# Putting the second group of scores behind the second q projection in each step of a banded-attention loop

## Chip, cores and metric

The kernel runs on the 8 cores of one Trainium2 chip. Each core takes 2048 of the 16384 tokens and computes its share of one layer alone. The metric is the device time of the slowest core in microseconds; TensorE's clock has two levels, 1.2 and 2.4 GHz, and the profile tells which was granted.

## What is computed

One layer: attention over a band of 17 neighbours, a residual and a layer norm, then a mixture of experts (two of eight, and a shared one), again with residual and layer norm. The change touches only the attention:

```python
def _L0_attn_ref(x, Wq, Wkv, q_g, q_b, k_g, k_b, Wwin, bwin, Wout):
    E = 1024; H = 16; D = E // H; K = 17
    q = _ln(silu(x @ Wq).reshape(B, L, H, D), q_g, q_b)
    kv = silu(x @ Wkv)
    k = _ln(kv[..., :C].reshape(B, L, H, D), k_g, k_b).reshape(B, L, C)
    v = kv[..., C:]
    wp = silu(x @ Wwin + bwin)
    ...
    scores = stack([einsum('blhd,blhd->blh', q, k_pad[:, w:w + L]) for w in range(K)]) * SCALE
    soft_mask = sigmoid((width[..., None] - rel) * sharp[..., None])
    attn = softmax(scores - (1.0 - soft_mask) * 10000.0, axis=-1)
    out = sum(attn[..., w][..., None] * v_pad[:, w:w + L] for w in range(K))
    return silu(out.reshape(B, L, C) @ Wout)
```

## The kernel before

The core's tokens are cut into 19 attention tiles of 112 queries (`TQ`, `NAT`). A loop of 27 steps (`s`, `NS`) is written out once for each engine: TensorE's list in `prog_tensor`, ScalarE's in `prog_scalar`, VectorE's in `prog_vector`, and lists for GpSimd and SyncE, whose queues issue the transfers. Each engine works through its list strictly in the order written, and semaphores tie the lists together. So a step holds pieces of several tiles in different stages: step `s` projects q and k for two of the eight 128-feature columns of a unit of four tiles (`proj`, steps 0 to 19, 448 and 464 tokens wide and 256 and 272 in the last unit), computes the scores of tile `s - 4`, the softmax of tile `s - 5`, and the weighted values of tile `s - 6`. Later steps add the output projection, the residual and norm of a token tile, the router, and pieces of the shared expert (`fill`).

Scores come as a full 112 x 128 product for each head. `scores(i, w)` (L768) makes eight matmuls for eight heads into the two PSUM banks `pS`; group `w = 1` uses the same banks as `w = 0`, so it waits (`a_S`) until ScalarE's `scores_out(i, 0)` (two copies, L1668) has emptied them. SyncE stores each group to DRAM (L507) and gathers the band of 17 out of it (L533). Queued on SyncE behind the second store of a step are the store of the probabilities (L518), a table load (L493), the band gather, the load of the `wide` tile (L546), and stores and loads of x.

`proj` (L671) alternates between the two banks `pP`; ScalarE empties each with a silu in `proj_out` (L1659). On ScalarE `band_tanh` (L1692) turns the softmax's exponent, which VectorE's `softmax_b` (from L1243) waits for. Behind `softmax_b` in VectorE's list is `att_turn_out` (L1193), the copy that frees TensorE's bank for the second turn `att_turn(i, 1)` (L791). `x_square` (L1697) sums squares for the norm, read by VectorE in `norm_x` (L1279). Every fourth step ends with `unit_rstd` on ScalarE: logarithms, exponentials and two table loads (L1600).

Of the kernel before, what the change touches and what calls it, by code (L numbers as in the profile page):

```python
# [62 lines left out]
def outproj_of(s):  # L63

    return TOKTILE_AT.get(s - 7)


def turn_of(s):

    return TOKTILE_AT.get(s - 8)  # L70


def projecting(s):
    return s < 20


def at_tile(s, lag):
    i = s - lag
    return i if 0 <= i < NAT else None
# [10 lines left out]
def fill_steps(s, place):  # L90

    first = sum(sum(v) for k, v in FILL.items() if k < s)
    row = FILL.get(s, (0,) * 5)
    first += sum(row[:place])
    return range(first, first + row[place])
# [30 lines left out]
def build_program():  # L126
# [44 lines left out]
    with contextlib.ExitStack() as st:  # L171
# [242 lines left out]
        def xt(c, col, n):  # L414
            return XT[:, XW * c + col:XW * c + col + n]
# [229 lines left out]
        def prog_tensor(pe):  # L645
# [9 lines left out]
            def bank_free(use):  # L655
                if use >= 2:
                    pe.wait_ge(a_P, use - 1)

            def proj(kind, n):

                u, c = n // 8, n % 8
                use = P_USE[(kind, n)]
                W = WQ if kind == "q" else WK
                col, w = (UT * u + 8, UQ[u]) if kind == "q" else (UT * u, UK[u])
                if u == 0:
                    pe.wait_ge(m_wqk[c // 2], 32)
                if c == 0:
                    pe.wait_ge(m_xT[u], 16)
                bank_free(use)
                for k in range(8):  # L670
                    ins = pe.matmul(pP[use % 2][:, 0:w],  # L671
                                    W[:, 1024 * c + 128 * k:1024 * c + 128 * k + 128],
                                    xt(k, col, w), start=k == 0, stop=k == 7)
                ins.then_inc(p_P, 1)
# [103 lines left out]
            def att_turn(i, w):  # L778
                n = nq(i)
                if w == 0:  # L780
                    pe.wait_ge(m_wide[i % 2], 16 * (i // 2 + 1))
                    mt = turn_of(i + 6 - 1)
                    prev = [m for m in range(NTT) if last_tile(m) + 8 <= i + 5]
                    if prev:
                        pe.wait_ge(a_xt, 2 * len(prev))
                    if i:
                        pe.wait_ge(v_at, 2 * i)
                else:
                    pe.wait_ge(v_at, 2 * i + 1)
                for t in range(8):  # L790
                    ins = pe.transpose(pTb[:, TQ * t:TQ * t + n],  # L791
                                       view(wide[i % 2], 1024 * w + t, [[8, 128]], n),
                                       ident[0:n, 0:n])
                ins.then_inc(p_at, 1)
# [85 lines left out]
            def fill(s, place):  # L880
                for k in fill_steps(s, place):
                    shared(k)
# [24 lines left out]
            for s in range(NS):  # L907
                i4, i6 = at_tile(s, 4), at_tile(s, 6)
                mo, mt = outproj_of(s), turn_of(s)
                pj = projecting(s)  # L910
                if i4 is not None:
                    scores(i4, 0)
                if pj:
                    proj("q", 2 * s)
                fill(s, 0)
                if i4 is not None:
                    scores(i4, 1)
                if pj:
                    proj("q", 2 * s + 1)
                fill(s, 1)  # L920
                if i6 is not None:
                    att_turn(i6, 0)
                if pj:
                    normed(2 * s)
                    proj("k", 2 * s)
                fill(s, 2)
                if i6 is not None:
                    att_turn(i6, 1)
                    att_values(i6, 0)
                if pj:  # L930
                    normed(2 * s + 1)
                    stat_q(2 * s)
                    proj("k", 2 * s + 1)
                if s == 24:
                    ranks(0)
                fill(s, 3)
                if i6 is not None:
                    att_values(i6, 1)
                if pj:
                    stat_q(2 * s + 1)  # L940
                if i4 is not None:
                    values(i4, 0)
                if s < NAT:
                    window(s)
                if pj:
                    stat_k(2 * s)
                if i4 is not None:
                    values(i4, 1)
                if pj:
                    stat_k(2 * s + 1)  # L950
                if mt is not None:
                    x_turn(mt, 0)
                if mo is not None:
                    outproj(mo, 0)
                fill(s, 4)
                if mt is not None:
                    x_turn(mt, 1)
                if mo is not None:
                    outproj(mo, 1)
                if mt is not None:  # L960
                    router(mt)
# [635 lines left out]
        def prog_scalar(a):  # L1597
# [34 lines left out]
            def proj_out(kind, n):  # L1632
                use = P_USE[(kind, n)]
                src = pP[use % 2]
                a.wait_ge(p_P, use + 1)
                if kind == "q":
                    w = UQ[n // 8]
                    if n >= 2:
                        a.wait_ge(p_sq, n - 1)
                    dst = sq[n % 2][:, 0:w]  # L1640
                elif kind == "k":
                    u, c = n // 8, n % 8
                    w = UK[u]
                    if c == 0 and u >= 2:
                        a.wait_ge(p_S, 4 * 4 * (u - 1))
                    dst = kr[u % 2][:, 464 * c:464 * c + w]
                elif kind == "v":
                    i, gi = n // 2, n % 2
                    w = 512
                    if i >= 4:  # L1650
                        a.wait_ge(p_av, 2 * (i - 4) + 2)
                    dst = vr[i % 4][:, 512 * gi:512 * gi + 512]
                else:
                    m, gi = n // 2, n % 2
                    w = 512
                    if m:
                        a.wait_ge(a_sq, m)
                    dst = wbuf[:, 512 * gi:512 * gi + 512]
                a.activation(dst, src[:, 0:w], AF.Silu).then_inc(a_P, 1)  # L1659
# [29 lines left out]
            def band_tanh(i):  # L1689
                n = nq(i)  # L1690
                a.wait_ge(v_L, i + 1)
                a.activation(band[i % 2][0:n, :], band[i % 2][0:n, :], AF.Tanh,  # L1692
                             scale=0.5).then_inc(a_e, 1)
# [36 lines left out]
            for s in range(NS):  # L1730
                i4, i5 = at_tile(s, 4), at_tile(s, 5)
                mo, mt = outproj_of(s), turn_of(s)
                pj = projecting(s)
                if i4 is not None:
                    scores_out(i4, 0)
                if pj:
                    proj_out("q", 2 * s)
                fill(s, 0)
                if i5 is not None:
                    band_tanh(i5)  # L1740
                if i4 is not None:
                    scores_out(i4, 1)
                fill(s, 1)
                if mt is not None:
                    x_square(mt)
                if pj:
                    proj_out("q", 2 * s + 1)
                    proj_out("k", 2 * s)
                fill(s, 2)
                if pj:  # L1750
                    proj_out("k", 2 * s + 1)
                if s == 24:
                    first_weight(0)
                fill(s, 3)
                if i4 is not None:
                    pen_tanh(i4)
                    proj_out("v", 2 * i4)
                if s < NAT:
                    window_out(s)
                if i4 is not None:  # L1760
                    proj_out("v", 2 * i4 + 1)
                if mt is not None:
                    x_turn_out(mt, 0)
                if mo is not None:
                    proj_out("o", 2 * mo)
                fill(s, 4)
                if mt is not None:
                    x_turn_out(mt, 1)
                if mo is not None:
                    proj_out("o", 2 * mo + 1)  # L1770
                if s % 4 == 3 and pj:
                    unit_rstd(s // 4)
# [414 lines left out]
```

## Time and profile before

| | |
|---|---|
| median of 3 runs | 1089.81 us (1086.9 to 1090.73) |
| profiled execution | 1090.03 us |
| span of its slowest core (core 4) | 1088.5 us |
| spans of the 8 cores | 1063.5 to 1088.5 us |
| busy on core 4: TensorE, VectorE, ScalarE, GpSimd | 841.2, 484.1, 366.3, 259.9 us |
| steps 4 to 19 on core 4 | about 69 to 469 us |

The profile shows one execution. A busy engine is not always a bound one: the shares are means over stages with different limits, so the step itself has to be read. An entry in brackets behind an instruction is the idle time of its engine just before it, and what ended that.

### The profile page before, as it was taken

What the parts mean: (1) busy time and instruction counts of PE and PEld (TensorE: products, weight loads), DVE (VectorE), ACT (ScalarE), POOL (GpSimd) and SP (SyncE); (2) the same over time, 40 slices, a digit from 0 to 9 for tenths busy, and PEclk for the clock granted to TensorE, in tenths of its full rate; (3) what the DMA queues carried; (4) which work ended last, traced back from release to release, by engine and by line L of the source; (5) the groups of instructions that cost most, each with busy time, mean ns of one, the idle gap of its engine ahead of it and who ended that gap; (6) DMA issues with size and microseconds to landing.
All of it is one profiled execution on the core that took longest, in us unless ns stands there. A gap on an engine that the chain in (4) does not pass through costs nothing.

```text
span 1088.5 us, 19230 instructions; the slowest of 8 cores (1063.5 to 1088.5 us)
## 1 busy us (share of the span) xinstructions
PE 841.2 (77%) x5783; PEld 449.1 (41%) x5783; DVE 484.1 (44%) x968; ACT 366.3 (34%) x602; POOL 259.9 (24%) x403
## 2 busy tenths in 40 slices
PE   1975887887888687855889998698999975897660
PEld 0543544544554454533444443344555432343220
DVE  1213554565666566553553536222223221336664
ACT  0243334455554434443421231012222221322433
POOL 3011222223222323242200001222222000006773
PEclk9988898899999888877998999899999988998985
DMA  8997666873986678739507138878873978878995
GB/s 163 164 163 143 134 130 138 182 157 114 179 188 150 136 167 203 165 115 175 164 30 175 60 120 276 271 151 121 138 136 105 269 187 313 314 285 268 321 328 218
DMA packets 64755, 196.44 MB, mean 180 GB/s; under 512 B 13556, under 2 KB 27508, under 8 KB 59956
## 3 DMA queue, kind: packets, MB, share of 16 engines
q0 software_dynamic: 18592, 71.31, 37.1%
q1 hardware_dynamic: 46068, 123.91, 35.0%
q8 instruction: 54, 0.88, 0.3%
q14 instruction: 41, 0.34, 0.1%
HBM read 174.14 MB, written 87.38 MB: 240 GB/s over the span
## 4 chain that ended last, share of the span: by engine, by line
PE 47%; DMA 19%; DVE 13%; issue 9%; ACT 6%; POOL 3%; DVEq 1%; SPq 1%; ACTq 0%; POOLq 0%
PE ps L1006 14%; PE ps L682 6%; PE ps L671 5%; DMA ydram<-yb 5%; PE ps L694 5%; DMA xg<-xbdram,toki 4%; PE ps L874 4%; PE ps L866 4%; DVE bden L1244 3%; DMA scdram<-sw 2%; ACT sw L1668 2%; DMA WK<-Wk 2%; DMA XT<-ydram,slots 2%; PE ps L987 2%; DMA yb<-ydram,slots 1%
## 5 line engine op out<-in xcount | busy, mean ns | idle before, releaser
L1006 PE MATMUL ps<-wall,xgT 128*128 x624 | 146.8, 390 | 0.7 <-issue 0.6
L1006 PEld LDWEIGHTS ps<-wall,xgT 128*128 128x128 bf16 x624 | 61.1, 100 | 69.9 <-issue 8.6
L671 PE MATMUL ps<-XT,WQ 128*128 128x448 bf16 (+1 forms) x320 | 71.6, 376 | 17.0 <-DMA WK<-Wk 17.0
L1092 PE MATMUL ps<-SD,hs 128*128 128x512 bf16 x256 | 64.6, 414 | 22.9 <-DVE xs L1565 12.8
L1668 ACT COPY sw<-ps 112x512 f32<-112x512 f32 (+1 forms) x76 | 77.1, 1121 | 12.1 <-PE ps L768 9.1
L1537 DVE TENSOR_TENSOR hb<-sil,ps 128x512 bf16<-128x512 f32 x39 | 26.8, 688 | 120.5 <-ACT sil L1792 120.5
L1006 PE MATMUL ps<-wall,XT 128*128 x264 | 63.6, 401 | 21.5 <-DVE yb L1550 18.5
L866 PE MATMUL ps<-XT,SG 128*128 128x512 bf16 x256 | 68.4, 415 | 14.0 <-DMA SU<-Su 9.1
L682 PE MATMUL ps<-WV,XT 128*128 128x512 bf16 x304 | 78.2, 405 | 0.0
L671 PE MATMUL ps<-XT,WK 128*128 128x464 bf16 (+1 forms) x320 | 73.7, 380 | 0.0
L1792 ACT ACTIVATE sil<-ps 128x512 f32<-128x512 f32 x39 | 23.3, 597 | 146.1 <-PE ps L1006 146.1
L2029 POOL DMA_INDIRECT xg<-xbdram,toki x39 | 37.5, 960 | 142.5 <-PE ps L987 118.7
L1955 POOL TENSOR_SCALAR ust<-ust 128x1 f32<-128x1 f32 x16 | 4.5, 282 | 247.6 <-DVE ust L1279 247.6
L874 PE MATMUL ps<-XT,SU 128*128 128x512 bf16 x256 | 61.6, 384 | 1.8 <-DVE lgall L1300 1.3
L694 PE MATMUL ps<-WO,XT 128*128 128x512 bf16 x256 | 60.2, 379 | 0.0
L1550 DVE TENSOR_SCALAR yb<-ps,probs 128x512 f32<-128x512 f32 x39 | 29.3, 751 | 68.0 <-DMA ydram<-yb 44.1
L791 PE MATMUL ps<-sb_ident,wide 112*128 112x112 bf16 (+1 forms) x304 | 27.5, 241 | 37.9 <-DVE att L1193 37.9
L1659 ACT ACTIVATE kr<-ps 128x464 bf16<-128x464 f32 (+1 forms) x40 | 21.0, 526 | 104.2 <-PE ps L671 104.2
L1659 ACT ACTIVATE vr<-ps 128x512 bf16<-128x512 f32 x38 | 22.7, 597 | 96.4 <-PE ps L682 96.4
L1308 DVE TENSOR_TENSOR hsb<-sil,ps 128x512 bf16<-128x512 f32 x32 | 21.9, 686 | 68.3 <-PE ps L874 65.4
L1716 ACT ACTIVATE sil<-ps 128x512 f32<-128x512 f32 x32 | 19.2, 599 | 98.1 <-PE ps L866 95.3
L1092 PEld LDWEIGHTS ps<-SD,hs 128*128 128x128 bf16 x256 | 26.1, 104 | 61.3 <-issue 37.7
(247 smaller groups left out, 1527.5 us busy)
## 6 DMA issues: line engine op xcount, KB each, us to landing
ydram<-yb SPq DMA_DIRECT2D x39, 512.0 KB, 3.6
scdram<-sw SPq DMA_DIRECT2D x36, 448.0 KB, 6.4
wall<-wgbdram SPq DMA_DIRECT2D x7, 2048.0 KB
xr<-x SPq DMA_DIRECT2D x16, 512.0 KB, 6.4
x1dram<-xr SPq DMA_DIRECT2D x16, 512.0 KB, 5.1
wide<-awdram SPq DMA_DIRECT2D x18, 448.0 KB, 4.9
wgbdram<-Wg POOLq DMA_DIRECT2D x7, 1024.0 KB, 13.0
wgbdram<-Wu POOLq DMA_DIRECT2D x7, 1024.0 KB, 12.9
```

The source lines that it names most:

```text
L671: ins = pe.matmul(pP[use % 2][:, 0:w], W[:, 1024 * c + 128 * k:1024 * c + 128 * k + 128], xt(k, col, w), start=k == 0, stop=k == 7)
L682: ins = pe.matmul(pP[use % 2][:], xt(k, TQ * i, 128), WV[:, 1024 * k + 512 * gi:1024 * k + 512 * gi + 512], start=k == 0, stop=k == 7)
L694: ins = pe.matmul(pP[use % 2][:], xt(k, 128 * m, 128), WO[:, 1024 * k + 512 * gi:1024 * k + 512 * gi + 512], start=k == 0, stop=k == 7)
L866: ins = pe.matmul(g[:], SG[:, 1024 * f + 128 * c: 1024 * f + 128 * c + 128], xt(c, 512 * tb, 512), start=c == 0, stop=c == 7)
L874: ins = pe.matmul(u[:], SU[:, 1024 * f + 128 * c: 1024 * f + 128 * c + 128], xt(c, 512 * tb, 512), start=c == 0, stop=c == 7)
L1006: ins = pe.matmul(out, lhsT, w.bitcast(BF16), start=first, stop=last)
L1092: ins = pe.matmul(b[z][:], hs[:, TOK * c + 128 * m: TOK * c + 128 * m + 128], SD[:, 1024 * c + 512 * z: 1024 * c + 512 * z + 512], start=c ...
L1244: chain(v.reciprocal(b3(bden, n), b3(bden, n)))
L1550: v.tensor_scalar(yb[t % 3][:, 512:1024], pairs[(t + 2) % 3][1][:], probs[:, t:t + 1], None, ALU.mult).then_inc(v_y, 1)
L1659: a.activation(dst, src[:, 0:w], AF.Silu).then_inc(a_P, 1)
L1668: ins = a.copy(view(sw[w], 4 * h, [[1, 4], [8, 128]], n), view(pS[h], 0, [[128, 4], [1, 128]], n))
L2029: q.indirect_dma_start(out=xg[t % 3][:], out_offset=None, in_=xb_dram, in_offset=bass.IndirectOffsetOnAxis(ap=toki[:, t:t + 1], axis=0)).t ...
```

## The change

In each step the second group of scores and its two copies trade places with the second q projection and its silu. TensorE: `proj("q", 2s+1)` now comes before `scores(i4, 1)`. ScalarE: `proj_out("q", 2s+1)` now comes directly behind `band_tanh`, ahead of `scores_out(i4, 1)` and `x_square`. VectorE, GpSimd and SyncE keep their lists. In the steps that no longer project (20 and later) nothing changes.

```diff
@@ prog_tensor @@
                 if pj:
                     proj("q", 2 * s)
                 fill(s, 0)
+                if pj:
+                    proj("q", 2 * s + 1)
                 if i4 is not None:
                     scores(i4, 1)
-                if pj:
-                    proj("q", 2 * s + 1)
                 fill(s, 1)
@@ prog_scalar @@
                 if i5 is not None:
                     band_tanh(i5)
+                if pj:
+                    proj_out("q", 2 * s + 1)
                 if i4 is not None:
                     scores_out(i4, 1)
                 fill(s, 1)
                 if mt is not None:
                     x_square(mt)
                 if pj:
-                    proj_out("q", 2 * s + 1)
                     proj_out("k", 2 * s)
```

## Rows read from the trace of the kernel before

**Rows 1.** The cores: span and mean granted clock

```profile
core 4: 1088.5 us, clock 0.903
```

**Rows 2.** Waits, 69 to 469 us: who waited for whom, total us, times, longest

```profile
DVE lgall L1299 <- PE ps L844: 46.1, 10, 8.3
...
PE ps L768 <- ACT sw L1668: 32.3, 16, 6.5
PE ps L791 <- DVE att L1193: 26.5, 13, 3.0
```

**Rows 3.** The chain that ended last, in one step: start, length (us), what

```profile
216.84 1.49 ACT sw L1668 x2
...
218.66 0.59 ACT sq L1659
...
224.45 0.62 DVE att L1193
```

**Rows 4.** The same step in order of time: start, length, instruction [idle before]

```profile
219.01 0.43 PE L768 MATMUL ps<-kr,qr 64*112 64x128 bf16 x8 [0.73 <-ACT sw L1668]
219.13 0.41 ACT L1692 ACTIVATE band<-band 112x272 f32<-112x272 f32 x1
...
219.37 1.69 PE L671 MATMUL ps<-XT,WQ 128*128 128x448 bf16 x8
...
219.59 2.06 ACT L1668 COPY sw<-ps 112x512 f32<-112x512 f32 x2
...
221.43 1.07 ACT L1697 ACTIVATE wbuf<-xr 128x1024 f32<-128x1024 f32 x1
...
225.21 0.68 PE L791 MATMUL ps<-sb_ident,wide 112*128 112x112 bf16 x8 [1.92 <-DVE att L1193]
225.28 0.32 SPq L533 DMA_DIRECT2D band<-scdram  x1
...
226.09 0.16 DVE L1279 SCALAR_TENSOR_TENSOR ust<-ust 128x1 f32<-128x1 f32 x1 [0.17 <-DVE ust L1277]
```

**Rows 5.** In order of time: the unit's first step from 159.70 us

```profile
168.24 0.68 PE L768 MATMUL ps<-kr,qr 64*112 64x128 bf16 x8 [6.49 <-ACT sw L1668]
...
168.85 3.17 PE L671 MATMUL ps<-XT,WQ 128*128 128x448 bf16 x8
...
173.72 0.62 DVE L1193 COPY att<-ps 128x896 bf16<-128x896 bf16 x1
...
174.76 0.66 PE L791 MATMUL ps<-sb_ident,wide 112*128 112x112 bf16 x8
```

**Rows 6.** In order of time: the unit's first step from 266.28 us

```profile
272.82 0.67 PE L768 MATMUL ps<-kr,qr 64*112 64x128 bf16 x8 [4.49 <-ACT sw L1668]
...
279.39 0.67 PE L791 MATMUL ps<-sb_ident,wide 112*128 112x112 bf16 x8 [0.85 <-DVE att L1193]
```

**Rows 7.** The chain that ended last, in the first unit's step

```profile
84.32 10.95 DMA scdram<-sw
```

**Rows 8.** By step: stretch, length, busy by engine, PEclk, DMA share, GB/s

```profile
120.85:139.44 18.59, 15.41 (x144) 9.32 (x142) 11.84 (x21) 8.18 (x15) 4.34 (x7) 1.00 0.73 155
139.44:159.70 20.26, 17.05 (x143) 9.94 (x142) 8.56 (x17) 8.17 (x15) 1.88 (x2) 0.92 0.74 162
...
187.91:216.23 28.32, 25.02 (x194) 14.28 (x194) 16.15 (x30) 12.54 (x21) 7.24 (x12) 0.82 0.87 183
216.23:241.15 24.92, 20.41 (x195) 12.39 (x192) 15.82 (x30) 12.29 (x21) 6.51 (x10) 1.00 0.74 159
...
345.34:369.63 24.29, 17.32 (x179) 10.90 (x176) 16.13 (x32) 12.24 (x20) 5.87 (x11) 0.97 0.52 143
...
393.46:418.83 25.37, 20.35 (x185) 13.55 (x184) 14.54 (x28) 11.77 (x21) 6.96 (x11) 0.87 0.90 191
...
444.71:468.59 23.88, 19.57 (x176) 12.82 (x173) 14.90 (x32) 11.14 (x19) 6.09 (x11) 0.86 0.46 135
```

**Rows 9.** TensorE in order of time: the narrow step from 393.46 us

```profile
402.22 0.94 PE L791 MATMUL ps<-sb_ident,wide 112*128 112x112 bf16 x8 [2.95 <-DVE att L1193]
```

## What the change is predicted to do

> **What bounds the kernel now.** I read the cores first: core 4 is the slowest, with a span of 1088.5 us at a mean granted clock of 0.903 [rows 1]. The profiled execution took 1090.03 us, 1.5 us more than that span and 0.2 us more than the median of the three runs shown, so I add to it as it stands. The change acts only in steps 4 to 19 of the attention loop, on this core the stretch from 69 to 469 us. There I read the table of waits, then the chain of one step, then that step in order of time, and last the granted clock step by step.
>
> The waits name the place that the change is aimed at. Between 69 and 469 us TensorE stands idle ahead of the second group of scores (L768) for 32.3 us in sixteen steps, because ScalarE still copies the first group out of the same two PSUM banks; and it stands idle ahead of the second turn of the attention weights (L791) for 26.5 us in thirteen, waiting for VectorE's copy of the first turn [rows 2]. The reader should ask which of the two ends last. The chain of the step that begins at 216.23 us answers: it goes from the first scores to ScalarE's two copies (216.84), ScalarE's silu of the first projection (218.66) and, through VectorE's softmax, to its copy of the turn (224.45) [rows 3]. TensorE's second scores and second projection are not on it. In order of time the same is seen [rows 4]: TensorE waits 0.73 us ahead of the second scores at 219.01, works through the second projection, a turn, a normalisation and the first k projection, and waits again, 1.92 us, until 225.21. Whatever is saved at the first wait is lost at the second.
>
> **The change part by part.** *TensorE.* Nothing is added or removed: eight score matmuls, which take about 0.36 us (219.01 to 219.37), change places with eight projection matmuls, which take 1.69 us of records [rows 4]. The second projection then runs straight behind the first, from about 218.28 to 219.97. Its bank was last drained by the output projection of the step before, so its own wait is met. The scores behind it find ScalarE done (its copies end by about 218.9), so the 0.73 us are gone and the first k projection ends that much earlier. But the second turn still needs VectorE's copy that begins at 224.45 [rows 3], and the pause ahead of it grows from 1.92 to 1.92 + 0.73 = 2.65 us. First-order gain of such a step: zero.
>
> *ScalarE.* Behind the tanh of the band at 219.13 it now does the silu of the second projection (0.6 us, as its twin at 218.66 [rows 3]) and only then the second pair of score copies. The tanh, which starts VectorE's softmax, keeps its place, so the chain does not move. The silu can begin at about 220.1, and the copies start at about 220.65 in place of 219.59 [rows 4], some 1.05 us later. Behind them the square of the residual, at 221.43 now, moves by as much to about 223.5 for its end; VectorE first needs it at 226.09 [rows 4], so 2.5 us of VectorE's own work hide it. Without that cover it would cost 1.05 us a step.
>
> *SyncE and the transfers.* The moved copies also release SyncE's second store of scores, which goes out about 1.05 us later. Queued behind it on SyncE are the store of the probabilities, the table load, the band gather (issued at 225.28 [rows 4]), the load of the wide tile, and the stores and loads of x. The probabilities are not ready before VectorE ends its softmax at about 224.2, and by then the late store is out, so only the gather waits longer for its landing. Its reader is the next softmax on VectorE, which now stands idle for 46.1 us in ten such steps, 4.6 us each, ahead of the router's result [rows 2]; that hides 1.05 us. GpSimd's queue is passed by nothing.
>
> *Steps at a unit's start.* Every fourth step ScalarE is late, because it computes reciprocal roots with two table loads ahead of its copies. At 168.24 TensorE has waited 6.49 us, then runs the second projection in 3.17 us, at 1.2 GHz [rows 5]. With the change that projection falls into the wait. The next bound is VectorE's copy at 173.72, 0.62 us long, after which the turn could start at about 174.45 in place of 174.76 [rows 5]: 0.3 us gained. In the step of 272.82 the wait is 4.49 us, but the pause at the second turn is already 0.85 us [rows 6], so there is no gain, and that pause grows to some 2.6 us. In the first such step, and in the step after it, the store of the first scores, 10.95 us from 84.32 us, stands on the chain [rows 7] and TensorE's gain ends in a longer wait behind it: zero.
>
> *The clock.* What is left is the shape of TensorE's idle time: two pauses of 0.73 and 1.92 us become one of 2.65 us. The clock of the steps shows what a pause can do [rows 8]. Eight steps with full-width projections have a pause of 1.8 to 1.9 us ahead of the second turn (the first and the last of them stand in the rows). In four the clock falls to 1.2 GHz behind that pause (20.26 us and 28.32 us among them); in four it stays at 2.4 GHz through it (18.59 us and 24.92 us among them; the last one's 0.97 comes from waits at its very end). In the three narrow steps from 393.46 to 468.59 the pause is some 2.95 us [rows 9], and the mean clock is 0.86 to 0.87 in all three [rows 8]. So 1.9 us: four of eight; 2.95 us: three of three. A pause of 2.65 us lies 0.73/1.03 = 0.7 of the way between them, and I take 0.7 of the four steps that are spared today. Price of a fall: 28.32 - 24.92 = 3.4 us where the clock is low long (mean 0.82), and 20.26 - 18.59 = 1.7 us for a short one in the early steps without a residual [rows 8]. A longer pause lets the clock fall earlier against the resumed work, so I take the high price for three steps and the low one for the early step: 0.7 x (3 x 3.4 + 1.7) = 8.3 us. The step of 272.82, whose pause grows from 0.85 to some 2.6 us, is a coin's toss at 3.4 us: 1.7 us. Bounds: none of these falls (0 us), or all four, this step and its narrow twin a unit later at 3.4 us each, 20.4 us, and up to 3 us more if a short fall of today turns into a long one. A gain is not excluded either, since other phases may spare a step that falls today (the 28.32 us one: 3.4 us).
>
> **Sum:** -0.3 + 8.3 + 1.7 = +9.7 us, so 1090.0 + 9.7 = 1099.7, rounded 1100 us. I let the delay run through to the end undiminished: the later loads are issued behind the last projections and shift with them. Own range of this case: 1094 to 1113 us.
>
> The Trainium skill, in Perfetto Trace Analysis, section Matmul Optimizations, says that the matmul engine scales its power with its use, so that matmuls should run back to back in batches. That speaks for the change as much as against it, since it makes one longer batch and one longer pause. By the batch alone the time would be that of the second rival, by the pause that of the forecast.
>
> **The rivals.** *First, not slower: the wait only moves.* If a pause of 2.65 us does no more to the clock than one of 1.92 us, only the 0.3 us are left: 1089.7 us. It decides if the clock falls in about four of the eight full-width steps as today. For it: the work between the pauses is the same in sum. Against it: the three narrow steps [rows 8, 9].
>
> *Second, faster: the longer batch keeps the clock up.* From the first scores to the first k projection TensorE would now run some 6.3 us without a break. If that spares the falls priced above on core 4, 3.4 + 1.7 = 5.1 us are gained: 1085 us. Against it: the falls come behind the pause, which gets longer.
>
> *Third, faster: the removed wait is saved whole.* That needs VectorE's copy to come earlier too, and no operation ahead of it on the chain is moved [rows 3]. It would give 12 x 0.73 us and, in four late steps, the 1.69 us of a projection: 15.5 us, 1074.5 us. The Trainium skill, in Perfetto Trace Analysis, section Optimizing Tensor Performance, wants independent matmul groups to rotate through PSUM banks so that the evacuation of one overlaps the next; by that rule alone this is the outcome.
>
> *Fourth, slower by another way: the late scores.* If VectorE's softmax came to wait for the band, 1.05 us in each of fifteen steps would be some 16 us: 1106 us. It decides only where VectorE's slack is under 1.05 us; the mean above is 4.6 us.
>
> **How the numbers follow.** Chances: forecast 0.55, first rival 0.25, second 0.13, third 0.03, fourth 0.04. The range takes in the first rival and the forecast's own range and leaves out the second and third: 1086 to 1113 us. A measurement of this kernel can tell about 0.3%, 3.3 us, from no change. Faster by more than that: 0.13 + 0.03 = 0.16. Within it: 0.25. Slower: 0.55 + 0.04 = 0.59.
>
> **What would show it.** In the profile of the changed kernel the wait ahead of L768 should fall from 32.3 us to below 15, and the wait ahead of L791 should grow from 26.5 us by about 0.73 us a step and more in the late ones. ScalarE's second copies should start about a microsecond later against the step's start, the band's tanh at the same place. The full-width steps should show a mean clock below 1.00 in six or seven of eight, with lengths near 28 us more than once. If the pause grows and the clock does not fall, the first rival holds and the clock step of this forecast is wrong. If the pause at L791 does not grow, the claim that VectorE's copy sets the step is wrong. If VectorE waits for the band gather, it is the fourth.

## The result, and the profile after

The changed kernel takes 1098.54 us (median) against 1089.81 us: a ratio of 1.0093, with a 95% interval of 1.0075 to 1.0111. It is slower by some 9 us; 1100 us had been forecast. In some runs one die works at a lower clock and the time is longer: the two medians here hold such runs (without them 1097.63 and 1088.36 us), the ratios and the table further down leave them out. The profiled execution took 1096.65 us, and in it core 3 is the slowest and no longer core 4 [rows 1]:

```profile
core 3: 1095.1 us, clock 0.882
core 4: 1089.2 us, clock 0.885
```

The cores differ in the later parts of the program from one execution to the next: from the start of step 20 to the end they took 597 to 620 us before and 599 to 613 us after. So the loop that the change touches is read on core 4 here as it was before, and means over all eight cores stand beside it. Those means are read from the first scores of each step on each core. By them step 20 starts at 479.2 us in place of 469.4, 9.8 us later, and the rest takes 606.3 us in place of 607.7. Nearly the whole loss lies in steps 6 to 19: 359.2 us against 348.5.

The waits of core 4 from 69 to 481 us, first TensorE's and then two lines of VectorE's, answer to [rows 2]:

```profile
PE ps L791 <- DVE att L1193: 38.8, 14, 3.8
PE ps L768 <- ACT sw L1668: 18.7, 8, 5.0
...
DVE lgall L1299 <- PE ps L844: 46.1, 9, 8.4
...
DVE band L1221 <- DMA rkb<-ktdram: 27.0, 4, 16.5
```

Ahead of the second scores (L768) 13.6 us are saved, ahead of the second turn (L791) 12.3 us are added. What the one wait gives, the other takes. VectorE's wait for the router is what it was, and it doesn't wait for the band gather (the 27.0 us are for a table load, 24.7 us before). One step in order of time shows where the wait went. It begins at 214.90 us, its twin before at 216.23 [rows 3, 4]:

```profile
214.90 0.43 PE L768 MATMUL ps<-kr,qr 64*112 64x128 bf16 x8
215.26 3.20 PE L671 MATMUL ps<-XT,WQ 128*128 128x448 bf16 x16
...
217.81 0.41 ACT L1692 ACTIVATE band<-band 112x272 f32<-112x272 f32 x1
...
218.39 0.43 PE L768 MATMUL ps<-kr,qr 64*112 64x128 bf16 x8
...
219.06 2.03 ACT L1668 COPY sw<-ps 112x512 f32<-112x512 f32 x2
...
219.49 1.73 PE L671 MATMUL ps<-XT,WK 128*128 128x464 bf16 x8
...
223.13 0.61 DVE L1193 COPY att<-ps 128x896 bf16<-128x896 bf16 x1
...
223.89 0.73 PE L791 MATMUL ps<-sb_ident,wide 112*128 112x112 bf16 x8 [2.67 <-DVE att L1193]
...
224.78 0.16 DVE L1279 SCALAR_TENSOR_TENSOR ust<-ust 128x1 f32<-128x1 f32 x1 [0.17 <-DVE ust L1277]
...
226.14 3.25 PE L671 MATMUL ps<-XT,WK 128*128 128x464 bf16 x8
```

Both projections run as one block of sixteen matmuls and the second scores start without a wait. ScalarE's tanh comes 2.91 us after the step's start (2.90 before), its second copies after 4.16 us (3.36 before), VectorE's copy of the turn after 8.23 us (8.22 before), the second turn after 8.99 us (8.98 before). TensorE has saved 0.73 us and stands idle for 2.67 us in place of 1.92. Up to here the step costs nothing. Behind the pause it does: the first k projection took 1.73 us, the second, of the same size, takes 3.25 us at 1.2 GHz. The granted clock by step on core 4 (columns as in [rows 8]), steps 6 to 17:

```profile
120.22:141.58 21.36, 18.11 (x142) 10.58 (x141) 11.36 (x21) 8.21 (x15) 4.32 (x7) 0.84 0.59 125
141.58:160.19 18.61, 15.29 (x142) 9.28 (x141) 8.54 (x16) 8.21 (x15) 1.88 (x2) 1.00 0.74 177
160.19:189.71 29.52, 22.41 (x159) 11.99 (x159) 14.52 (x28) 12.58 (x23) 9.07 (x20) 0.83 0.60 122
189.71:214.90 25.19, 21.74 (x192) 12.76 (x193) 15.34 (x29) 12.38 (x21) 6.66 (x11) 0.93 0.87 187
214.90:243.19 28.29, 24.72 (x195) 14.31 (x194) 15.39 (x30) 12.18 (x21) 6.31 (x10) 0.82 0.68 162
243.19:269.48 26.29, 22.88 (x194) 13.48 (x193) 15.46 (x32) 12.17 (x21) 5.88 (x11) 0.87 0.39 120
269.48:300.02 30.54, 24.35 (x193) 14.28 (x192) 16.02 (x30) 15.63 (x28) 9.24 (x17) 0.83 0.70 153
300.02:325.17 25.15, 21.74 (x193) 13.01 (x192) 15.21 (x30) 12.18 (x21) 6.46 (x10) 0.93 0.75 181
325.17:351.43 26.26, 22.86 (x193) 13.47 (x192) 15.29 (x30) 12.16 (x21) 6.29 (x10) 0.87 0.63 136
351.43:379.17 27.74, 21.68 (x180) 12.83 (x178) 15.45 (x32) 12.11 (x20) 5.87 (x11) 0.79 0.47 128
379.17:405.96 26.79, 22.27 (x150) 13.56 (x150) 11.08 (x23) 10.92 (x22) 7.38 (x14) 0.70 0.69 148
405.96:431.67 25.71, 20.20 (x183) 13.47 (x184) 14.48 (x28) 11.65 (x21) 7.00 (x10) 0.87 0.82 183
```

Of the eight full-width steps that don't begin a unit (all but those from 160.19 and 269.48, and the last two, which are narrow) seven have a mean clock below 1.00; before it was four that fell behind the pause. Over all eight cores 56 of 64 such steps fall behind it in place of 35. From 189.71 us on the falls come in three sizes: 0.93 with a step of 25.2 us, 0.87 with 26.3 us, 0.79 to 0.82 with 27.7 to 28.3 us, against 24.9 us for a step at full clock (the early step from 120.22 us takes 21.4 us against 18.6). Over steps 6 to 19 a core spends 105.4 us at 1.2 GHz in place of 65.7 (mean of eight).

The steps at a unit's start, and one narrow step, on TensorE of core 4 in order of time [rows 5, 6, 9]:

```profile
168.74 0.68 PE L768 MATMUL ps<-kr,qr 64*112 64x128 bf16 x8 [4.98 <-ACT sw L1668]
...
174.94 0.68 PE L791 MATMUL ps<-sb_ident,wide 112*128 112x112 bf16 x8 [1.40 <-DVE att L1193]
...
276.02 0.68 PE L768 MATMUL ps<-kr,qr 64*112 64x128 bf16 x8 [2.98 <-ACT sw L1668]
...
282.58 0.94 PE L791 MATMUL ps<-sb_ident,wide 112*128 112x112 bf16 x8 [2.48 <-DVE att L1193]
...
390.49 0.67 PE L791 MATMUL ps<-sb_ident,wide 112*128 112x112 bf16 x8 [2.27 <-DVE att L1193]
...
414.71 0.69 PE L791 MATMUL ps<-sb_ident,wide 112*128 112x112 bf16 x8 [3.77 <-DVE att L1193]
```

The wait ahead of the second scores is shorter by about 1.5 us in the first two, and here too the second turn waits longer: 1.40 us where there was no wait, 2.48 us where there were 0.85.

### The profile page after: what moved, and what is told of

Read it like the earlier page. It is cut to its first block, busy times and chain, and to the rows that moved or that the text cites. A ratio compares the mean times of both kernels' runs of the same rounds, so it can differ in the third digit from the quotient of the medians.

```text
span 1095.1 us, 19230 instructions; the slowest of 8 cores (1070.5 to 1095.1 us)
## 1 busy us (share of the span) xinstructions
PE 857.5 (78%) x5783; PEld 456.8 (42%) x5783; DVE 481.0 (44%) x968; ACT 365.0 (33%) x602; POOL 262.2 (24%) x403
## 4 chain that ended last, share of the span: by engine, by line
PE 49%; DMA 19%; DVE 12%; issue 8%; ACT 6%; POOL 4%; SPq 1%; DVEq 1%; ACTq 0%; POOLq 0%
PE ps L1006 13%; PE ps L682 6%; PE ps L671 6%; DMA xg<-xbdram,toki 5%; PE ps L694 5%; DMA ydram<-yb 4%; PE ps L866 4%; PE ps L874 4%; DVE bden L1244 3%; DMA yb<-ydram,slots 3%; DMA WK<-Wk 2%; DMA SU<-Su 2%; ACT sw L1668 2%; PE ps L987 1%; PE ps L805 1%
## 5 line engine op out<-in xcount | busy, mean ns | idle before, releaser
L1006 PE MATMUL ps<-wall,xgT 128*128 x624 | 144.3, 385 | 0.8 <-issue 0.6
L671 PE MATMUL ps<-XT,WK 128*128 128x464 bf16 (+1 forms) x320 | 88.7, 437 | 0.0
L682 PE MATMUL ps<-WV,XT 128*128 128x512 bf16 x304 | 82.2, 421 | 0.0
L671 PE MATMUL ps<-XT,WQ 128*128 128x448 bf16 (+1 forms) x320 | 62.1, 350 | 16.4 <-DMA WK<-Wk 16.4
L1793 ACT ACTIVATE sil<-ps 128x512 f32<-128x512 f32 x39 | 23.3, 598 | 143.1 <-PE ps L1006 143.1
L791 PE MATMUL ps<-sb_ident,wide 112*128 112x112 bf16 (+1 forms) x304 | 29.0, 248 | 49.2 <-DVE att L1193 49.2
L671 PEld LDWEIGHTS ps<-XT,WK 128*128 128x128 bf16 x320 | 37.0, 120 | 35.2 <-issue 20.2
L1308 DVE TENSOR_TENSOR hsb<-sil,ps 128x512 bf16<-128x512 f32 x32 | 21.9, 685 | 67.0 <-PE ps L874 64.0
```

Of the source, the lines that this page charges most:

```text
L671: ins = pe.matmul(pP[use % 2][:, 0:w], W[:, 1024 * c + 128 * k:1024 * c + 128 * k + 128], xt(k, col, w), start=k == 0, stop=k == 7)
L682: ins = pe.matmul(pP[use % 2][:], xt(k, TQ * i, 128), WV[:, 1024 * k + 512 * gi:1024 * k + 512 * gi + 512], start=k == 0, stop=k == 7)
L1006: ins = pe.matmul(out, lhsT, w.bitcast(BF16), start=first, stop=last)
```

## The experiments

The theory: the change is free by itself, the pause ahead of the second turn grows, and the loss is the clock that falls behind that pause. The rivals: the late scores delay VectorE; the order itself loses overlap; the longer pause isn't what moves the clock. The two profiles above already speak against a loss of overlap in the ordinary full-width steps, those that don't begin a unit. Take the five of them between 187.91 and 345.34 us on core 4, and their like on the other cores. Where such a step spends no time at 1.2 GHz (sixteen times before, three times after), it takes 24.8 to 24.9 us in both kernels, and where it spends more than 10 us there (five and six times), 28.2 to 28.3 us in both. One of the three, on core 0 of the kernel after:

```profile
216.74:241.53 24.79, 20.36 (x195) 12.39 (x192) 15.82 (x30) 12.17 (x21) 6.51 (x10) 1.00 0.72 162
```

All results in one table. Steps 6 to 19 and their time at 1.2 GHz are means over eight cores of the profiled execution; the times are medians, and the intervals are of the ratio to the kernel before on the same chip.

| kernel | steps 6 to 19 | at 1.2 GHz | time | ratio (95%) |
|---|---|---|---|---|
| before | 348.5 | 65.7 | 1088.36 | |
| after | 359.2 | 105.4 | 1097.63 | 1.0093 (1.0075 to 1.0111) |
| TensorE's half alone | 359.0 | 102.0 | 1096.69 | 1.0081 (1.0050 to 1.0112) |
| ScalarE's half alone | 347.3 | 61.9 | 1086.94, 1088.98 | none |
| after, fillers | 343.0 | 34.6 | 1082.88 | 0.9945 (0.9919 to 0.9971) |
| before, fillers | 337.5 | 26.0 | 1077.3 | 0.9904 (0.9869 to 0.9939) |
| after, fillers in all steps | 337.7 | 17.5 | 1075.23 | 0.9913 (0.9880 to 0.9945) |
| before, k moved | 372.3 | 116.9 | 1115.08 | 1.0227 (1.0136 to 1.0317) |
| before, k and values moved | 322.9 | 46.5 | 1057.6 | 0.9736 (0.9699 to 0.9773) |
| after, k and values moved | 328.7 | 66.8 | 1065.52 | 0.9796 (0.9760 to 0.9832) |
| after, no reciprocal | 317.6 | 42.7 | 1050.83 | one run |

**Each half alone.** TensorE's half:

```diff
                     proj("q", 2 * s)
                 fill(s, 0)
-                if i4 is not None:
-                    scores(i4, 1)
                 if pj:
                     proj("q", 2 * s + 1)
+                if i4 is not None:
+                    scores(i4, 1)
```

> TensorE's half of the change alone: the second scores stand behind the second q projection on TensorE, ScalarE keeps its old list. Clock theory (the longer single pause lets TensorE's clock fall more often): the pause ahead of L791 is 2.6 to 2.7 us in the full-width steps as with the whole change, the wait ahead of L768 is gone there, the steps 6 to 19 take about 10 us more than before, 1095 to 1102 us. Rival (what costs is ScalarE's list, which makes the scores, the square or the k silu late): without the new list the time is that of before, 1087 to 1092 us.

ScalarE's half:

```diff
                     band_tanh(i5)
+                if pj:
+                    proj_out("q", 2 * s + 1)
                 if i4 is not None:
                     scores_out(i4, 1)
...
                 if pj:
-                    proj_out("q", 2 * s + 1)
                     proj_out("k", 2 * s)
```

> ScalarE's half alone: the silu of the second q projection stands ahead of the second score copies, TensorE keeps its old list. The copies then wait for a projection that TensorE makes later, and start some 2 us later than before, twice the lateness of the whole change. Clock theory: TensorE's two waits stay 0.7 and 1.9 us, the clock falls as often as before, 1087 to 1093 us. Rival (late scores): the store, the gather and the softmax come late by twice as much as with the whole change, so it loses more than the 9 us of the whole change, 1100 to 1110 us.

TensorE's half alone is the whole loss: 1096.69 us, 359.0 us in steps 6 to 19, 102.0 us of them at 1.2 GHz. ScalarE's half rests on two runs, 1086.94 and 1088.98 us, too few for a ratio, but its steps are as long as those of the kernel before. Its second copies come 5.42 us after the step's start (3.36 before), 2.06 us late and so later than with the whole change. The waits of its TensorE (69 to 468 us, core 0) are of the sizes of [rows 2] as well:

```profile
PE ps L768 <- ACT sw L1668: 32.1, 16, 6.5
PE ps L791 <- DVE att L1193: 26.6, 13, 3.0
```

So the late copies of the scores cost nothing that can be seen, and the rival that has VectorE wait falls.

**Fillers in the pause.** Projection matmuls whose results are overwritten at once stand ahead of the second turn, so that TensorE works where it would wait. The edit, here for the kernel after (11 matmuls in a full-width step, 26 in a narrow one; in the kernel before 8 and 20):

```diff
+            def busy(s, wide, narrow):
+                use = P_USE[("k", 2 * s + 1)]
+                u, c = s // 4, 2 * s % 8
+                bank_free(use)
+                for k in range(wide if u < 4 else narrow):
+                    pe.matmul(pP[use % 2][:, 0:UK[u]],
+                              WK[:, 1024 * c + 128 * (k % 8):
+                                 1024 * c + 128 * (k % 8) + 128],
+                              xt(k % 8, UT * u, UK[u]), start=True, stop=True)
...
                 fill(s, 2)
+                if i6 is not None and pj and s % 4:
+                    busy(s, 11, 26)
                 if i6 is not None:
                     att_turn(i6, 1)
```

> The changed kernel with idle TensorE time filled: in the steps with a pause ahead of L791 that do not begin a unit, 11 extra matmuls of 464 columns (26 of 272 in the last unit) whose result is overwritten stand ahead of L791. They are extra work and can shorten nothing by themselves. Clock theory: the clock stays at 2.4 GHz behind the pause, the full-width steps take 18.6 and 24.2 to 24.9 us each with a mean clock of 0.97 or more, and the time falls below that of the kernel before: 1078 to 1090 us. Rival (order or VectorE costs the time, the clock only follows): 1096 to 1102 us as with the change, or more by what the extra matmuls delay.

> The kernel before with its pause of 1.9 us filled the same way, 8 extra matmuls of 464 columns (20 of 272 in the last unit) ahead of L791. Clock theory: the falls behind the pauses of 1.9 us go too (four in eight full-width steps, one of them long on most cores, and those of the narrow steps), 1079 to 1087 us, and the two filled kernels lie within 4 us of each other. Rival (the falls of before cost nothing): 1088 to 1092 us.

Work that is thrown away makes both kernels faster: the one after comes to 1082.88 us, the one before to 1077.3 us, a little less than the 1079 us at the lower end of what was expected. By step, the kernel after with fillers (core 6):

```profile
158.74:191.35 32.61, 24.80 (x157) 13.49 (x157) 15.04 (x28) 12.56 (x23) 9.21 (x20) 0.79 0.72 124
191.35:216.22 24.87, 22.41 (x202) 13.41 (x203) 15.46 (x28) 12.38 (x21) 6.51 (x10) 1.00 0.80 179
216.22:241.08 24.86, 22.43 (x204) 13.44 (x203) 15.81 (x30) 12.17 (x21) 6.51 (x10) 1.00 0.72 171
```

The ordinary full-width steps with fillers are at full clock behind the pause on all cores, and the five of them named above take 24.8 to 24.9 us whichever the order. But the two kernels should have come within 4 us and are 5.6 us apart, 4.5 us by their ratios (the expectation below counts with 1084.76 us and so with 7 us). The traces put that into the three steps at a unit's start, which had no fillers: 30.4, 29.6 and 26.7 us (means of eight cores) against 28.0, 28.9 and 24.2 us. Is that a loss of overlap, or the clock again, behind the pauses of 1.40, 2.48 and 2.27 us? The same kernel with fillers in these steps as well bears on it:

```diff
-                if i6 is not None and pj and s % 4:
-                    busy(s, 11, 26)
+                if i6 is not None and pj:
+                    if s % 4:
+                        busy(s, 11, 26)
+                    else:
+                        busy(s, 4 if s == 8 else 9, 12)
```

> The changed kernel with filler matmuls ahead of the second turn in every step that projects, now also in the three steps at a unit's start (4, 9 and 12 of them, against pauses of 1.4, 2.5 and 2.3 us there). With fillers in the other steps alone the time was 1084.76 us, against 1077.3 us for the kernel before with fillers of its own, and the traces put the difference in the unit-start steps (30.4, 29.6 and 26.7 us against 28.0, 28.9 and 24.2 us, means of eight cores). Theory: in those steps too the clock falls behind the pause that the change opens ahead of the second turn, and that fall, not a lost overlap, is why the forecast's gain of 0.3 us there became a loss. Then the three steps come out near 28.5, 28.9 and 24.5 us, low-clock time in steps 6 to 19 falls from 34.6 to below 30 us a core, and the time is 1078 to 1082 us. Rival: the falls of these steps come from the wait of 3 to 6 us ahead of the second scores, which the fillers don't touch; then the three steps and the time stay where they were, 1083 to 1087 us.

The time falls to 1075.23 us (the kernel before took 1086.12 us beside it), some 3 us below the range that was expected, and the three steps come to 27.9, 29.2 and 24.2 us. The step from 157.07 us and the one behind it on core 3, by step and then its TensorE in order of time:

```profile
157.07:184.97 27.90, 21.09 (x164) 11.82 (x163) 14.98 (x28) 12.57 (x23) 9.22 (x20) 0.94 0.63 135
184.97:209.81 24.84, 22.52 (x205) 13.42 (x204) 15.48 (x28) 12.38 (x21) 6.51 (x10) 1.00 0.91 192
```

```profile
165.63 0.67 PE L778 MATMUL ps<-kr,qr 64*112 64x128 bf16 x8 [4.99 <-ACT sw L1683]
...
169.68 0.95 PE L726 MATMUL ps<-XT,WK 128*128 128x464 bf16 x4
171.83 0.68 PE L801 MATMUL ps<-sb_ident,wide 112*128 112x112 bf16 x8 [1.21 <-DVE att L1208]
...
173.35 1.73 PE L671 MATMUL ps<-XT,WK 128*128 128x464 bf16 x8
```

The wait ahead of the second scores is unchanged (4.99 us). Ahead of the second turn (L801 here) TensorE works on the four fillers (0.95 us at L726) and still waits 1.21 us, and the k projection behind it takes 1.73 us: no second fall. With the fillers the two orders take the same, 337.7 and 337.5 us for steps 6 to 19, and have the same ratio to the kernel before within their intervals. No loss of overlap is seen: what the change costs in the loop is the clock. This is clean for the ordinary steps. In the three steps at a unit's start the kernel before had no fillers and spent 24.1 us at 1.2 GHz against 16.8; whether it would gain by fillers there was not tried.

**Useful work in the pause.** If fillers help, the second k projection, which follows the second turn, should help more:

```diff
                 fill(s, 2)
+                if pj:
+                    proj("k", 2 * s + 1)
                 if i6 is not None:
                     att_turn(i6, 1)
                     att_values(i6, 0)
                 if pj:
                     normed(2 * s + 1)
                     stat_q(2 * s)
-                    proj("k", 2 * s + 1)
```

> The kernel before with the second k projection, work that has to be done anyway, moved ahead of the second turn (L791) on TensorE, into the pause of 1.9 us. Theory (VectorE's copy sets the step up to that turn, TensorE's own work behind it): the pause ahead of the turn shrinks to 0.4 us or less, the 1.6 to 1.7 us of the projection leave the part behind it, but VectorE's copy ahead of the second weighted values (the 1.16 us wait of before) then ends later than TensorE, so that wait grows to some 2.8 us in steps with a router and eats most of the gain there; with fewer falls of the clock 1075 to 1088 us. Rival (the pause is needed by something behind the turn): 1088 to 1092 us.

It came out 2.3% slower (1.4 to 3.2%), 1115.08 us: the expectation was wrong in sign. TensorE's waits (core 2, 69 to 499 us), and one of its steps:

```profile
PE ps L805 <- DVE XT L1200: 29.4, 14, 2.7
...
PE ps L791 <- DVE att L1194: 5.4, 12, 0.8
```

```profile
192.63:223.36 30.73, 25.72 (x191) 15.45 (x192) 15.47 (x28) 12.49 (x21) 6.51 (x10) 0.78 0.75 158
```

The pause is gone ahead of the second turn and has come back, just as long, ahead of the second weighted values (L805), which wait for VectorE to turn the first ones out; that projection had been their cover. This wait had been expected; what had not is that the clock falls during it, in all six ordinary full-width steps in which it lasts 2.7 us on this core (mean 0.78 in the one shown). So that consumer was moved too, behind the values of the next tile, in both orders:

```diff
                 fill(s, 3)
-                if i6 is not None:
-                    att_values(i6, 1)
                 if pj:
                     stat_q(2 * s + 1)
                 if i4 is not None:
                     values(i4, 0)
+                if i6 is not None:
+                    att_values(i6, 1)
```

> As the kernel before it, and the second weighted values moved behind the first v projection on TensorE, so that VectorE's copy ahead of them is covered too. Theory: both waits are filled with work that has to be done, each of the eleven steps with a pause loses 1.5 us or more and the clock stays at 2.4 GHz behind the pause: 1060 to 1075 us. Rival (the wait only moves on to the next semaphore, as it did in the change): 1080 to 1090 us.

> The changed kernel with the same two moves. Theory: its one pause of 2.65 us takes the k projection of 1.6 to 1.7 us and leaves about 1 us, too little to bring the clock down often; the wait of 0.73 us at the scores is gone, but VectorE's copy still sets the turn, so the time is within 5 us of the kernel before with the same moves: 1058 to 1075 us, against 1098 of the change alone. Rival (the new order of the scores costs time by itself): 8 us or more above the kernel before with the same moves.

The kernel before with both moves takes 1057.6 us, 2.6% less than as it was, somewhat below the range that was expected, and beats both kernels. TensorE's waits on core 3 (69 to 441 us), and two steps:

```profile
PE ps L791 <- DVE att L1194: 5.6, 12, 1.2
PE ps L805 <- DVE XT L1200: 3.5, 6, 0.6
```

```profile
206.51:230.84 24.33, 22.10 (x196) 12.89 (x194) 15.82 (x30) 12.31 (x21) 6.51 (x10) 0.93 0.72 177
230.84:253.49 22.65, 20.41 (x195) 12.25 (x193) 16.14 (x32) 12.30 (x21) 5.88 (x11) 1.00 0.47 144
```

The clock doesn't stay up in every step, as the first of the two shows.

With the change's order on top it takes 1065.52 us, 8 us more (6.5 by the ratios), where 5 had been allowed and 8 would have spoken for a cost of the order itself. Some of the pause is still there: 21.9 us ahead of the second turn from 69 to 475 us on its slowest core, and 66.8 us at 1.2 GHz in place of 46.5. Of the 8 us the loop shows 5.8 (328.7 against 322.9), and its parts (means of eight cores) tell where. The eight ordinary full-width steps take the same, 177.4 us against 177.3, although the 1.1 us that are left of the pause are still followed by a fall in four of them on core 4, where few falls had been expected. The two full-width steps at a unit's start take 53.5 us against 55.7, the four narrow steps 97.8 against 89.9. In the narrow steps the shorter k projection fills little of the pause, here the one from 399.61 us on core 4 (2.85 us):

```profile
408.27 0.69 PE L791 MATMUL ps<-sb_ident,wide 112*128 112x112 bf16 x8 [2.85 <-DVE att L1194]
```

In the kernel before with both moves its like (core 3) has 0.78 us:

```profile
406.27 0.68 PE L791 MATMUL ps<-sb_ident,wide 112*128 112x112 bf16 x8 [0.78 <-DVE att L1194]
```

So here too it is a pause left open that goes with the loss, in the narrow steps. What is lost outside the loop is not accounted for; in the profiled execution, the longest of the four (1071.19 us), cores 2 and 3 had a granted clock of 0.80 and 0.81 from 890 to 970 us where the other six had 0.96 to 0.98.

**The chain that sets the pause.** If VectorE's softmax sets the start of the second turn, a shorter softmax shortens the pause. The kernel after, without the reciprocal of 1.85 us on that chain:

```diff
                 chain(v.tensor_scalar(b3(bden, n), L, -1.0, 1.0, ALU.mult, ALU.add))
-                chain(v.reciprocal(b3(bden, n), b3(bden, n)))
```

> The changed kernel without VectorE's reciprocal of the softmax (1.86 us in the chain of each step; that part of the computation is left out). Theory (VectorE's chain sets the pause): the pause ahead of L791 falls from 2.67 to some 0.7 us in the full-width steps, the clock no longer falls behind it, and the steps are shorter: 1055 to 1075 us. Rival (another wait holds the turn): the pause stays above 2 us and the time within 10 us of the change.

```profile
PE ps L768 <- ACT sw L1667: 18.7, 8, 5.0
PE ps L791 <- DVE att L1193: 12.0, 12, 1.9
```

On core 4 (69 to 435 us) the wait ahead of L768 is the same 18.7 us, the one ahead of L791 fell from 38.8 to 12.0 us, and the program took 1050.83 us, a little less than the 1055 to 1075 us expected. In none of the ordinary full-width steps, on any core, does the clock fall behind the turn. VectorE's chain sets the pause.

## Why the forecast came out near, and which of its steps missed

*The wait moves to the second turn, first-order gain zero: held.* In ordinary steps the pause was to be 2.65 us and is 2.57 to 2.71 us; tanh, VectorE's copy and the turn keep their places to 0.01 us. The third rival (a saving of 15.5 us) falls by the same rows.

*ScalarE's second copies 1.05 us later, hidden: held, with a size off.* They came 0.80 us later. The fourth rival falls, since ScalarE's half alone is as fast as the kernel before.

*The pause lets the clock fall: held as the mechanism, and its sum only as a sum.* Seven of eight full-width steps fell, where six or seven were forecast, and fillers in the pause take the whole loss away; the first two rivals fall with that. But the term was 8.3 us, from falls at one high price of 3.4 us, and the mean over eight cores is 5.8 us for these steps (191.6 to 197.4 us). Four of the seven falls on core 4 cost only 0.3 or 1.4 us, and the step of 28.32 us before [rows 8] shrank to 25.19 us. The bounds had allowed for such a trade; the value taken had not. The trace before already held the low price: of its four falls on core 4, the two that [rows 8] don't show (the steps from 241.15 and 320.11 us) took 25.13 and 25.23 us, 0.2 and 0.3 us above a step at full clock.

*The step from 159.70 us gains 0.3 us: wrong.* The first-order part is there: the second turn comes 14.75 us after the step's start, 15.06 before, which is the 0.31 us. But the prediction asked only whether the turn would come earlier and not whether TensorE would stand idle ahead of it. A pause of 1.40 us opened, and behind it the clock fell again on six of eight cores and stayed low on a seventh: the step became 1.3 us longer (mean of eight). The run with fillers in these steps puts it down to the clock: 27.9 us, and no fall behind that pause.

*The first two steps, zero [rows 7]: held in sum*, 2.1 us gained in the first and 1.9 us lost in the next (means of eight).

*The step from 266.28 us, a coin's toss, +1.7 us: held as a number, by luck*, +1.6 us (mean of eight). It had been put as a fall of 3.4 us with even odds; the clock was low behind the pause on all eight cores, at half that price. *Its narrow twin, taken at nothing, with a fall in the bounds alone: missed*, +2.3 us. Its pause grew from 1.59 to 2.27 us, and on core 4 the step went from 23.83 to 26.79 us, its mean clock from 0.82 to 0.70. The three later narrow steps, which fell before as well, changed by -0.2 us in sum.

*The wait ahead of L768 falls below 15 us: missed*, 18.7 us on core 4. The 0.7 us waits are gone, but 1.25 us stay in the first narrow step and 0.5 to 0.6 us in each later one, and in the second early step the wait rose from 2.34 to 4.82 us.

*Sum.* 5.8 + 1.3 + 1.6 + 2.3 - 0.2 = 10.8 us in steps 6 to 19 (10.7 unrounded), where 8.3 - 0.3 + 1.7 = 9.7 had been put. The two errors, falls too dear and falls left out, nearly cancelled.

*The delay runs through to the end: held in the mean, not core by core.* Step 20 starts 9.8 us later and the spans are 8.3 us longer (means of eight). Core 4, on which the sum was made, was 12.5 us late at step 20 and ended 0.7 us later; core 3 was 4.7 us late and ended 16.7 us later. That the time came within 2 us of the forecast is in part luck, by this and by the errors that cancelled.

One longer batch ahead of one longer pause didn't keep the clock up (1.0093 times the kernel before); fillers in the pause did (0.9913). The Trainium skill, in Perfetto Trace Analysis, section Matmul Optimizations, wants matmuls back to back in batches; the run with fillers agrees with that. In the step at 214.90 us TensorE's next matmuls wait for VectorE's copy out of PSUM, and the projection goes from 1.73 to 3.25 us. The Trainium skill, in TensorE: Matmul & The Clock Gate, section Loop structure matters more than you think, says that the loop nest decides whether the clock stays up and that VectorE's copy out of PSUM doesn't break it as long as the next matmuls follow at once. In that step this condition is broken, and the trace agrees.

## What to carry to other kernels

Before reordering an engine's list, find the wait that ends last in the step. If that isn't the one removed, the time saved is added to the later pause, and several short pauses merge into one long one, which on TensorE can cost more than the wait did. Whatever is moved into a pause had been covering something where it stood: look up who waits next, and move that too.

## What the runs showed beyond expectation

Useless work pays: 11 matmuls more in each ordinary step, 2.3 us of TensorE's time, and a few in the others, took the changed kernel from 1.0093 to 0.9913 times the kernel before. A pause of 1.40 us was enough for a fall, in a step where TensorE had already waited 4.98 us a little earlier, while the step from 141.58 us stayed at full clock through one of 2.64 us, and with fillers a pause of up to 1.33 us in the former step was followed by no fall on any core. Length alone doesn't decide it, and what does is not settled by these runs. Time at 1.2 GHz is a fair measure of a step's cost while the order is the same but no absolute one: the kernel after with fillers in all steps spends 17.5 us there, the fastest complete kernel 46.5.
